# First attention of a two-layer kernel: transposes of probabilities and keys moved from TensorE to DMAs, weight loads split by matrix, roots of the keys taken without a factor

**Trace summary.** One profiled execution on the slowest core, in us unless ns is written; L12 is line 12 of the kernel. 1 busy time (PEld: TensorE's weight loads), 2 busy tenths in 40 slices (PEclk: granted clock), 3 DMA queues, 4 the chain that ended last, 5 costly groups with the idle time before them and its releaser, 6 DMA issues. The chain is left out here.

```text
span 2432.1 us, 47623 instructions
## 1 busy us (share of the span) xinstructions
PE 2106.7 (87%) x12640; PEld 1243.6 (51%) x12640; DVE 1558.0 (64%) x3522; ACT 1162.9 (48%) x2432; POOL 752.4 (31%) x1315
## 2 busy tenths in 40 slices
PE   1699999999999991299938999999999697899999
PEld 1355555555555550144425666666676353444444
DVE  7577667667676564699866768778666588422221
ACT  2456655666666664177724433535344376311211
POOL 1344444444444442466512333333333100000000
PEclk8799999999999996699969999999999899899999
DMA  4100100010010012100013343433332442000000
GB/s 160 57 0 6 52 0 4 0 52 4 0 52 0 0 69 87 39 0 0 0 48 85 59 104 59 96 54 59 59 61 52 99 122 77 1 18 9 9 17 17
DMA packets 165220, 102.57 MB, mean 42 GB/s; under 512 B 139072, under 2 KB 141120, under 8 KB 163584
## 3 DMA queue, kind: packets, MB, share of 16 engines
q1 hardware_dynamic: 164832, 101.11, 16.7%
q10 hardware_dynamic: 288, 0.26, 0.0%
HBM read 63.58 MB, written 4.21 MB: 28 GB/s over the span
## 5 line engine op out<-in xcount | busy, mean ns | idle before, releaser
L1046 POOL TENSOR_SCALAR l0x_probs<-l0x_probs,l0x_recip 128x256 f32<-128x256 f32 x256 | 119.2, 483 | 317.1 <-DVE l0x_recip L788 317.1
L73 PE MATMUL l0x_out<-l0x_W,l0x_oT 128*128 (+1 forms) x768 | 182.3, 380 | 25.4 <-DVE l0x_oT L813 24.7
L625 ACT ACTIVATE l1x_probs<-l1x_masked,l1x_bias 128x256 f32<-128x256 f32 x256 | 127.7, 500 | 159.5 <-DVE l1x_halves L805 88.1
L73 PE MATMUL l1x_proj<-l_xT,l1x_W 128*128 (+1 forms) x1536 | 181.1, 274 | 17.6 <-DVE l1x_W L919 16.7
L73 PE MATMUL l0x_proj<-l0x_W,l_xT 128*128 (+1 forms) x768 | 180.0, 385 | 16.3 <-DVE l0x_W L919 16.3
L625 ACT ACTIVATE l0x_probs<-l0x_score,l0x_bias,l0x_gain_q 128x256 f32<-128x256 f32 x256 | 142.3, 566 | 98.9 <-DVE l0x_bias L772 98.8
L73 PE MATMUL l0x_proj<-l0x_W,all_cT 128*128 (+1 forms) x768 | 186.4, 379 | 0.8 <-ACT l0x_natural L636 0.8
L73 PEld LDWEIGHTS l1x_proj<-l_xT,l1x_W 128*128 (+1 forms) x1536 | 150.8, 98 | 51.6 <-DVE l1x_W L919 17.0
L73 PE MATMUL l1x_out<-l1x_W,l1x_oT 128*128 (+1 forms) x768 | 171.2, 379 | 0.0
L1056 POOL TENSOR_SCALAR l1x_recip_up<-l1x_recip,l1x_mask_now 128x2 f32<-128x2 f32 x128 | 46.2, 361 | 390.1 <-DVE l1x_recip L788 285.6
L1966 PE MATMUL f1w_sums<-f1w_hot,f1w_spread 128*128 128x344 f16 (+1 forms) x688 | 125.2, 334 | 22.8 <-DVE f1w_hot L1949 22.7
(11 more groups left out here) (234 smaller groups left out, 4584.8 us busy)
## 6 DMA issues: line engine op xcount, KB each, us to landing
f1w_idx<-in_gu_idxT SPq DMA_DIRECT2D x32, 344.0 KB, 4.6
l_stage<-in_wq SPq DMA_DIRECT2D x8, 1024.0 KB, 5.1
l_stage<-in_wo SPq DMA_DIRECT2D x8, 1024.0 KB, 9.4
f1w_idx<-in_down_idxT SPq DMA_DIRECT2D x42, 128.0 KB, 2.6
all_x<-in_x SPq DMA_DIRECT2D x4, 1024.0 KB, 14.3
f0w_late<-in_out_wT SPq DMA_DIRECT2D x4, 1024.0 KB, 11.1
out_x<-all_x SPq DMA_DIRECT2D x16, 256.0 KB, 2.0
l_stage<-in_gate_wT SPq DMA_DIRECT2D x3, 1024.0 KB, 7.0
```

The costliest lines, as they stand in the source:

```text
L73: mm = pe.matmul(out, lhs(a, k), rhs(b, k), start=first and n == 0, stop=last and n == len(passes) - 1)
L625: ins = nc.scalar.activation(probs[:, h % 2, qt, :], src, ACT.Exp, bias=bias[:, h, qt:qt + 1], scale=gain_q[:, qt, h:h + 1] if rms else -1 ...
L1046: ins = nc.gpsimd.tensor_scalar(probs[:, h % 2, qt, :], probs[:, h % 2, qt, :], recip[:, h, qt:qt + 1], PROB_UP, ALU.mult, ALU.mult)
```

**Timings so far.**

- time, median of 3 (lowest to highest): 2436.36 us (2433.98 to 2438.08)
- the profiled execution, its time and span: 2433.93 us, 2432.1 us
- first attention, steady part (stretch 200 to 900 us): 32 iterations in all, of which the stretch holds 27
- busy in the stretch from 500 to 600 us: PE, DVE, ACT, POOL: 96.22, 67.39, 59.81, 46.77 us
- busy in the stretch from 1500 to 1600 us (second attention): 96.83, 74.03, 47.25, 32.84 us
- granted clock in both stretches: 1.00
- transposing DMAs: none in the first attention, 128 in the second

**Computes.**

```python
def rmsnorm(x, g, eps=EPS):
    var = jnp.mean(jnp.square(x), axis=-1, keepdims=True)
    return x * jax.lax.rsqrt(var + eps) * g
q = (hidden_states @ Wq).reshape(B, Sq, H, D)
k = (encoder_hidden_states @ Wk).reshape(B, Skv, H, D)
v = (encoder_hidden_states @ Wv).reshape(B, Skv, H, D)
q = rmsnorm(q, gq)
k = rmsnorm(k, gk)
scores = jnp.einsum('bqhd,bkhd->bhqk', q, k) * scale
attn = jax.nn.softmax(scores, axis=-1)
out = jnp.einsum('bhqk,bkhd->bqhd', attn, v)
out = out.reshape(B, Sq, H * D)
return out @ Wo
...
x = x + _L0_xattn_ref(_layernorm(x, axis=-1), ctx_1024, L0_xattn_Wq, L0_xattn_Wk, L0_xattn_Wv, L0_xattn_Wo, L0_xattn_gq, L0_xattn_gk)
x = x + _L0_ffn_ref(_layernorm(x, axis=-1), L0_ffn_gate_w, L0_ffn_gate_b, L0_ffn_val_w, L0_ffn_val_b, L0_ffn_out_w, L0_ffn_out_b)
x = x + _L1_xattn_ref(_layernorm(x, axis=-1), ctx_1024, mask_BxS2_bf1, L1_xattn_Wq, L1_xattn_Wk, L1_xattn_Wv, L1_xattn_Wo)
x = x + _L1_ffn_ref(_layernorm(x, axis=-1), L1_ffn_lut, L1_ffn_gate_idx, L1_ffn_up_idx, L1_ffn_down_idx)
```

**Change tried.** In the first attention (`rms`):

- The probabilities go the way of the second attention: GpSimd multiplies by the reciprocal and writes the high halves, VectorE the low ones (`dve_low`), a DMA turns both for each head. The 16 transposes of an iteration on TensorE (`pe_turn_probs`) and the copies out of PSUM (`act_probsT`, `dve_probsT`) are gone.
- The keys are projected ahead of the queries. Scaled by their roots on GpSimd, they are split into halves in their natural layout (`act_k`, `dve_k`), and two DMAs turn them (`sp_k`). Only the queries are still turned by TensorE; they alone carry the gains of both.
- There are four projection banks and no `turn_ps`. All four scores of unit a lie at the end of iteration i, with the second half of the output between scores 1 and 2.
- The sync engine now issues six transposing DMAs in each iteration. The next group's weights are loaded in three portions (queries; keys and values; output) behind the keys' DMAs of three iterations; the feed-forward block's first three matrices' pieces come one by one in the last group.
- The keys' root is taken of the sum plus a constant instead of a scaled sum plus EPS, so the factor on the root (`norm_k`) is gone.
- The mask's preparation moves from the start of the program into the second attention.

```diff
-        kT = s.sb("kT", [P, AHEAD, 2, KV, S], F16)
+        if rms:
+            k_halves = s.sb("k_halves", [P, ST, 2, HG, P], F16)
+            kT = s.sb("kT", [P, ST, 2, HG, P], F16)
+        else:
+            kT = s.sb("kT", [P, AHEAD, 2, KV, S], F16)
         v = s.sb("v", [P, 2, 2, ST, WK], F16)
         probs = s.sb("probs", [P, 2, ST, S])
-        if rms:
-            probsT = s.sb("probsT", [P, 2, 2, ST, 2, S], F16)
-        else:
-            halves = s.sb("halves", [P, 2, 2, ST, S], F16)
-            probsT = s.sb("probsT", [P, HG, 2, ST, ST, P], F16)
-            recip_up = s.sb("recip_up", [P, HG, ST])
+        halves = s.sb("halves", [P, 2, 2, ST, S], F16)
+        probsT = s.sb("probsT", [P, HG, 2, ST, ST, P], F16)
...
-        proj_ps = [s.ps(f"proj{n}", [P, 512]) for n in range(2 if rms else 4)]
-        if rms:
-            turn_ps = [s.ps(f"turn{n}", [P, 512]) for n in range(2)]
+        proj_ps = [s.ps(f"proj{n}", [P, 512]) for n in range(4)]
         score_ps = [s.ps(f"score{n}", [P, ST, S]) for n in range(2)]
         out_ps = [s.ps(f"out{n}", [P, 512]) for n in range(2)]
...
+                if n < 2:
+                    pe.wait_ge(s_v_lo, 2 * a - 2 + n + 1)
+                elif n < 4:
+                    pe.wait_ge(s_qk_lo, 2 * a - 2 + n - 2 + 1)
                 else:
-                    pe.wait_ge(s_v_lo, 2 * a + m - 4 + 1)
...
+        needs = (2, 2, 2, 2, 3, 3) if rms else (1, 2, 2, 3)
+
         def pe_project(pe, a, b, par, n):
             free_proj(pe, a, n)
-            out = proj_ps[n % 2 if rms else n]
+            out = proj_ps[n % 4]
             if rms:
                 tt = n % 2
-                if n < 2:
+                if n in (2, 3):
                     mm = exact_product(pe, out[:, :], lambda p, k: xt(p, k, b, tt), lambda p, k: w_q(par, p, k), KD)
                 else:
                     mm = exact_product(pe, out[:, :], lambda p, k: ct(p, k, b, tt),
-                                       lambda p, k: w_kv(par, p, n // 2, k), KC)
+                                       lambda p, k: w_kv(par, p, 1 + n // 4, k), KC)
...
-        def pe_turn_qk(pe, a, n):
-
-            if n < 2:
-                pe.wait_ge(s_copied, 4 * a + 2)
-            else:
-                pe.wait_ge(s_scaled, 2 * a + 2)
-            if n < 2:
-                pe.wait_ge(s_pt_lo, 4 * a - 1 + n)
-            else:
-                pe.wait_ge(s_qk_lo, 4 * a + n - 1)
+        def pe_turn_q(pe, a, n):
+
+            pe.wait_ge(s_copied, 4 * a + 4)
             for h in range(2):
                 for tt in range(ST):
-                    mm = nc.tensor.transpose(turn_ps[n % 2][:, h * S + tt * P:h * S + (tt + 1) * P],
-                                             natural[:, 2 * (n // 2) + tt, 2 * (n % 2) + h, :], g.ident32[:, :])
+                    mm = nc.tensor.transpose(proj_ps[2 + n][:, h * S + tt * P:h * S + (tt + 1) * P],
+                                             natural[:, 2 + tt, 2 * n + h, :], g.ident32[:, :])
             mm.then_inc(s_turned, 1)
...
+        def kt(part, h, i):
+            if rms:
+                return kT[:, :, part, h, :]
+            return kT[:, buf(kT, i), part, h * KV // HG, :].rearrange("p a c -> p (a c)")
 
         def pe_scores(pe, i, h):
             if h % 2 == 0:
 
                 pe.wait_ge(s_qk_lo, QKL * i + QKL - 1 + h // 2)
+            if rms and h == 0:
+                for tt in range(ST):
+                    pe.wait_ge(s_kflip[tt], 16 * i)
...
             for tt in range(ST):
-                mm = exact_product(pe, score_ps[h % 2][:, tt, :],
+                out = score_ps[h % 2][:, tt, :]
+                mm = exact_product(pe, out.rearrange("p (t k) -> p t k", t=ST) if rms else out,
...
-        def pe_turn_probs(pe, i, h):
-            pe.wait_ge(s_norm, 4 * i + h + 1)
-            if rms:
-                if h < 2:
...
 
             if pair == 0:
                 pe.wait_ge(s_v_lo, (2 if rms else 1) * (i + 1))
             pe.wait_ge(s_x, 2 * i - 1 + pair)
...
-
+            for h in (2 * pair, 2 * pair + 1):
+                pe.wait_ge(s_flip[h], 16 * i)
             if rms:
-                for h in range(2):
-                    c = (2 * pair + h) * P
-                    mm = product(2 * pair + h + 1, out_ps[pair][:, h * S:(h + 1) * S],
-                                 lambda p, k: v[:, buf(v, i), p, k, c:c + P].rearrange("p a c -> p (a c)"), lambda p, k: probsT[:, p, pair, k, h, :])
+                for h in (2 * pair, 2 * pair + 1):
+                    mm = exact_product(pe, out_ps[pair][:, (h % 2) * S:(h % 2 + 1) * S].rearrange("p (t q) -> p t q", t=ST),
+                                       lambda p, k: v[:, buf(v, i), p, k, h * P:(h + 1) * P].rearrange("p a c -> p (a c)"),
+                                       lambda p, k: probsT[:, h, p, :, k, :], ST)
             else:
-                for h in (2 * pair, 2 * pair + 1):
-                    pe.wait_ge(s_flip[h], 16 * i)
                 mm = exact_product(pe, out_ps[pair][:, :].rearrange("p (h t q) -> p h t q", h=2, t=ST),
...
                 A(0)
-                pe_scores(pe, i, 2)
-                pe_turn_probs(pe, i, 0)
                 A(1)
-                pe_scores(pe, i, 3)
-                pe_turn_probs(pe, i, 1)
                 A(2)
+                A(3)
                 pe_values(pe, i, 0)
-                A(3)
-                pe_turn_probs(pe, i, 2)
-                pe_output(pe, i, 0, parB, (0,))
                 A(4)
-                pe_turn_probs(pe, i, 3)
+                A(5)
                 turn(0)
-                A(5)
+                turn(1)
                 pe_values(pe, i, 1)
-                turn(1)
-                turn(2)
-                pe_output(pe, i, 0, parB, (1,))
-                turn(3)
+                pe_output(pe, i, 0, parB)
                 score(0)
                 score(1)
                 pe_output(pe, i, 1, parB)
+                score(2)
+                score(3)
...
-            if rms:
-                act.wait_ge(s_pt, 4 * i + h - 1)
-            else:
-                act.wait_ge(s_pt_lo, 4 * i + h - 1)
+            act.wait_ge(s_pt_lo, 4 * i + h - 1)
...
-                                 ACT.Copy).then_inc(s_pt_hi, 1)
+        def act_k(act, a, tt):
+            act.wait_ge(s_scaled, 2 * a + tt + 1)
+            if not isinstance(a, int):
+                act.wait_ge(s_kflip[tt], 16 * a - 16)
+            settle(act, s_passed)
+            nc.scalar.activation(k_halves[:, tt, HI, :, :].rearrange("p h c -> p (h c)"),
+                                 natural[:, tt, :, :].rearrange("p h c -> p (h c)"), ACT.Copy,
+                                 scale=K_UP).then_inc(s_k_hi, 1)
 
...
+                act_exp(act, i, 2, parB)
                 if A:
                     act_square(act, a, 0)
-                act_probsT(act, i, 0)
-                act_exp(act, i, 2, parB)
+                act_exp(act, i, 3, parB)
                 if A:
                     act_square(act, a, 1)
-                act_probsT(act, i, 1)
-                if A:
                     act_square(act, a, 2)
-                act_exp(act, i, 3, parB)
+                    act_square(act, a, 3)
                 act_attention(act, i, 0)
                 if A:
-                    act_square(act, a, 3)
-                act_probsT(act, i, 2)
-                if A:
+                    act_k(act, a, 0)
                     act_v(act, a, 0)
-                act_probsT(act, i, 3)
-                if A:
+                piece(0)
+                piece(1)
+                if A:
+                    act_k(act, a, 1)
+                    act_v(act, a, 1)
                     act_qk(act, a, 0)
-                    act_v(act, a, 1)
                 act_attention(act, i, 1)
                 if A:
                     act_qk(act, a, 1)
-                    act_qk(act, a, 2)
-                    act_qk(act, a, 3)
+                piece(2)
+                piece(3)
+                if A:
                     act_exp(act, a, 0, parA)
                     act_exp(act, a, 1, parA)
-                for n in range(PER_PIECE):
-                    piece(n)
...
+        def dve_k(dve, a, tt):
+            dve.wait_ge(s_k_hi, 2 * a + tt + 1)
+            nc.vector.scalar_tensor_tensor(out=k_halves[:, tt, LO, :, :].rearrange("p h c -> p (h c)"),
+                                           in0=natural[:, tt, :, :].rearrange("p h c -> p (h c)"), scalar=K_UP,
+                                           in1=k_halves[:, tt, HI, :, :].rearrange("p h c -> p (h c)"),
+                                           op0=ALU.mult, op1=ALU.subtract).then_inc(s_k_lo, 1)
...
+                dve_bias(dve, i, 2)
+                dve_bias(dve, i, 3)
+                dve_low(dve, i, 1)
+                dve_recip(dve, i, 2)
                 if A:
                     dve_sum(dve, a, 0)
-                dve_bias(dve, i, 2)
-                dve_probsT(dve, i, 0)
-                dve_recip(dve, i, 2)
```

(194 more changed lines are left out.)

140 lines of the change are left out of this document (57 added, 83 removed).

**Effect.** Change in run time: -1.8%.

The changed kernel takes 2391.98 us (median of 4, 2389.9 to 2394.44) against 2435.49 us of the kernel before on the same chip: ratio 0.9819, 95% interval 0.9804 to 0.9834, 43.5 us less.

What follows compares the result with a forecast made beforehand. The prediction took TensorE to bound the first attention, busy 96.22 of 100 us. From 2436 us it took off 80 for removed transposes and added 31 for new waits: some 2387 us, range 2345 to 2425.

Steps and rivals of the forecast that it cites:

- TensorE's work: First attention: six groups of four transposes at 0.43 us leave TensorE, 2.6 us an iteration, 80 us over 31.
- The other engines: First attention: VectorE stays near 18 us plus the weights' pieces, ScalarE gets lighter, GpSimd about 1 us heavier.
- New waits: First attention: keys ready about 17 us into an iteration, TensorE at scores about 16; 1 us per iteration, 31 us.
- A wait of the fourth score for an exponential: First attention's scores: the fourth also waits for the second exponential, about 0.4 us.
- The sum of the loop: First attention's iterations: 80 us of removed work less 31 us of new waits, from 2436 to some 2387 us.
- 1 to 2 us more on the keys' path: First attention, the three iterations with weight splits: added pieces make the keys' lateness 1 to 2 us worse.
- Outside the first attention: The second attention's start and the feed-forward blocks should not move by more than a few us.
- The strongest way to the other side: First attention: keys' chain and turns on one DMA queue cost over 2.7 us an iteration, say 3.5; 2464 us.

**Why the prediction was right in the total, and where its steps were off.**

The forecast was 2387 us in a range of 2345 to 2425, and 2392 us were measured. Its main steps stand; two terms were missed or left out, and they partly cancel, so that the total came within 5 us is in part luck.

- **TensorE's work.** The step took six groups of four transposes out of an iteration at 0.43 us each, 2.6 us. TensorE's busy time in an iteration fell from 24.78 to 22.37 us, 2.4 us. Right.
- **The other engines.** VectorE was to stay near 18 us an iteration, ScalarE to get lighter and GpSimd about 1 us heavier. They went from 17.4 to 17.9, from 16.1 to 13.7 and from 11.8 to 12.7 us. Right.
- **New waits.** It added 1 us an iteration, because the keys' path (GpSimd, ScalarE, VectorE, DMA) would end 17 us after the iteration's start, about 1 us after TensorE reaches the scores. In an iteration without weight work TensorE reaches them 17.3 us after the start of its projections and the keys are there at 18.5. It waits there 1.13 us in the mean, and its idle time rose by 1.19 us. Right in size, and in where the wait shows. A wait of the fourth score for an exponential, 0.4 us, was also named; it is not among TensorE's waits. What the step did not see is that the keys' path is closed on itself: it begins with the scores of the same loop, runs through the exponential and the DMA turn (transposition) of head 1, waits in GpSimd's order, and ends with the next scores 23.75 us later. In an iteration without weight work that chain sets the period: TensorE is idle 1.58 us of these 23.75, and with the keys taken off the chain it is never idle and the period is 21.77 us. Nor is the wait before the scores all that the chain costs: the waits for the attention's output halves (`l0x_oT`), 24.9 us in iterations 2 to 31, fell to 2.8 us in that kernel.
- **The sum of the loop.** The forecast was 49 us less; iterations 2 to 31 gave 36.6 us, 1.22 us an iteration in place of 1.6: the removed work was a little smaller and the waits a little larger. The shortfall lies where weights are handled, in the first 24 of these 30 iterations with 1.12 us each; the last six gave 1.62 us each. The forecast had named 1 to 2 us more on the keys' path in three of these iterations, and took the same 1 us of waits for every iteration.
- **The last iteration** was not in the sum. In the changed kernel it has no projections of a next unit to cover the turns, so TensorE waits 6.41 and 3.15 us for turned probabilities, and it takes 22.8 us instead of 14.8: 8 us given back.
- **Outside the first attention** the forecast had no more than a few us. There the step failed: the kernel before with only the change outside the first attention, the mask's preparation moved into the second, is 10 us faster (ratio 0.996, 0.9947 to 0.9974). That is half of the 20.4 us that the loop (12.4) and the last iteration (8.0) lacked. Nothing in the forecast stood for it, and that the misses offset each other is luck.
- **The strongest way to the other side** was named as the keys' chain and the one queue of the turns costing over 2.7 us in every iteration, and 2464 us. TensorE's idle time rose by 1.19 us, and the queue added nothing to a turn's 3.0 to 3.1 us in the median.

The main cause of the measured outcome: the transposes of the probabilities left TensorE, which was busy for 96% of that stage and then worked 22.37 us an iteration in place of 24.78, and this was worth more than the result shows, since the keys' part of the change works against it. With the keys turned by TensorE again, and their halves placed in the other engines' orders to match, the kernel took 2340.9 us, ratio 0.9599 to before, where the whole change has 0.9819: TensorE did 8 more matmuls in each iteration, and the time fell by 55 us. With the keys taken past their roots and scaling (a kernel that leaves the keys' normalization out of the scores, with all turns and nearly all work still done) it took 2331.5 us, ratio 0.9552. And one small GpSimd instruction put back ahead of each of the keys' two scalings, which it delays by 0.28 us, cost 14 us, on an engine that is busy half of the time. So of the 99 us that separate the kernel before from the one with only the probabilities turned by DMAs, the keys' part of the change took 55 away. Some 10 of the 99 are the mask's move. How the rest divides between the transposes, the four projection banks, the new order of TensorE's work and the weight loads in portions is not shown: none of these was run alone. By their cost on TensorE's path, 0.43 us for four, the probabilities' 16 transposes come to 1.7 us an iteration, 53 us over 31, an estimate.

That the six turns share one queue is not the reason: in the median they land 3.0 to 3.1 us after their issue, as the four of the second attention do, and they do so also in the kernel with unscaled keys, which is 64 us faster with the same six. TensorE's work is not what sets the period after the change either, as more of it went with less time.

The chain can't be mended by order alone, or not in the way that was tried. With the keys' roots taken ahead of head 3 on GpSimd, the wait for keys fell to 2.8 us in a stretch of 750, and the kernel took 66 us more, because head 3's turn came late and the values waited for it, 96.9 us in the same stretch.

**What to carry to other kernels.**

Work moved from the busiest engine to a DMA is paid for in latency: 3 us to landing for a head's probabilities here, against 0.43 us of TensorE's path for the four transposes of a head. Here it was a gain for data whose consumer is far away (the product with the values comes after four projections), and a loss for data that is consumed last on a long path (the keys). After such a move, follow the path from the new wait backwards until it meets its own start: if it closes on itself and no engine is busy throughout, it may set the period; then small instructions on half idle engines count (0.48 us of 2 x 0.28 here), which is also the way to test it. And look at the last iteration of a pipelined loop, which had nothing left here to cover the new latency (8 us).

**What the runs showed that was not expected.**

- Turning the keys on TensorE needs 8 more matmuls and makes an iteration 24.67 - 23.23 = 1.44 us shorter. With them TensorE is never idle in the last five of these iterations, which have no weight work.
- A pair of VectorE instructions on 128x256 elements with a float16 result and float32 probabilities in SBUF took 2.43 us in place of 0.88 while GpSimd multiplied two 128x512 float32 tiles in SBUF, and those took 2.22 us in place of 2.04. It is not one case: in that kernel 62 such instructions ran beside GpSimd's multiplication and took 1.25 us each in the median, 194 did not and took 0.48.
- Moving the mask's few VectorE instructions (1.22 and 2.28 us) out of the start into the second attention, where they run while VectorE would otherwise wait for the DMA of the weights' maxima, gave 10 us and not 3; 0.15 us in each of the second attention's iterations without weight work is part of it and has no explanation here.
